# Eight heads share one PSUM bank of attention values, in 18 and 9 columns, with another item order

**Trace summary.** The page is one execution under the profiler, slowest core; times in us unless marked ns, Lnnn a source line. Parts: engine busy times, 40 slices in busy tenths (PEclk is TensorE's granted clock), DMA queues, the critical chain, the costliest instruction groups (busy, mean ns, idle before and its releaser), DMA issues.

```text
span 486.6 us, 8482 instructions; the slowest of 8 cores (480.4 to 486.7 us)
## 1 busy us (share of the span) xinstructions
PE 432.9 (89%) x3082; PEld 185.9 (38%) x3082; DVE 331.4 (68%) x597; ACT 264.1 (54%) x386; POOL 137.7 (28%) x224
## 2 busy tenths in 40 slices
PE   6698868588989899999999979999999999989992
PEld 5355533333444543544444344334333323222121
DVE  3898598978787875663646367778778676676132
ACT  4653233267877775545254436412222787879972
POOL 4366550002243350200220423464343213030011
PEclk9976558879999999999999988999999999999998
DMA  7765529720503000000000451766152100000000
GB/s 197 265 195 165 163 84 289 265 68 3 121 15 67 4 1 1 2 3 0 0 1 0 134 127 57 200 205 150 34 170 84 64 4 1 2 1 2 2 22 22
DMA packets 30512, 38.81 MB, mean 80 GB/s; under 512 B 3516, under 2 KB 24896, under 8 KB 29568
## 3 DMA queue, kind: packets, MB, share of 16 engines
q1 hardware_dynamic: 29416, 37.76, 27.1%
q10 hardware_dynamic: 1056, 0.52, 0.4%
HBM read 27.98 MB, written 10.09 MB: 78 GB/s over the span
## 4 chain that ended last, share of the span: by engine, by line
PE 46%; issue 7%; ACT 6%; DVE 5%; POOL 3%; POOLq 0%; DVEq 0%; ACTq 0%
PE PS L623 7%; PE PS L743 5%; PE PS L819 5%; PE PS L808 4%; PE PS L756 4%; PE PS L597 4%; PE PS L809 4%; ACT probs L939 3%; PE PS L570 3%; PE PS L554 2%; DVE nmax L1124 2%; PE PS L710 1%; PE PS L549 1%; PE PS L777 1%; PE PS L745 1%
## 5 line engine op out<-in xcount | busy, mean ns | idle before, releaser
L1124 DVE TENSOR_REDUCE nmax<-PS 128x2 f32<-128x1024 f32 (+3 forms) x152 | 171.7, 1162 | 30.7 <-PE PS L584 16.6
L939 ACT ACTIVATE probs<-PS 128x1024 f32<-128x1024 f32 (+1 forms) x160 | 142.9, 940 | 56.0 <-DVE PS L1141 38.4
L570 PE MATMUL PS<-kst,qst 48*128 48x512 bf16 (+3 forms) x384 | 64.6, 356 | 14.6 <-ACT probs L939 7.6
L597 PE MATMUL PS<-qst,kst 50*128 50x512 bf16 (+3 forms) x384 | 55.9, 342 | 7.7 <-ACT probs L939 3.5
L623 PE MATMUL PS<-probs,vb 128*9 128x512 f32 (+3 forms) x512 | 55.2, 514 | 2.6 <-ACT probs L939 1.5
L1440 POOL TENSOR_SCALAR_AFFINE_SELECT probs<-probs 128x256 f32<-128x256 f32 x64 | 25.2, 407 | 83.3 <-ACT probs L939 82.7
L1141 DVE TENSOR_TENSOR PS<-PS,biasT 128x512 f32<-128x512 f32 x64 | 36.6, 623 | 11.7 <-PE PS L597 11.5
L1329 POOL TENSOR_TENSOR st<-st,const 128x4 f32<-128x4 f32 x34 | 23.6, 704 | 73.8 <-ACT zb L952 49.1
L570 PEld LDWEIGHTS PS<-kst,qst 48*128 48x128 bf16 x384 | 19.7, 98 | 54.8 <-issue 16.7
L597 PEld LDWEIGHTS PS<-qst,kst 50*128 50x128 bf16 x384 | 15.7, 95 | 57.5 <-ACT probs L939 19.9
L1457 POOL TENSOR_TENSOR t<-t,biasT 128x512 f32<-128x512 f32 x22 | 27.8, 1267 | 32.7 <-DVE t L1305 25.5
(11 more groups left out here) (256 smaller groups left out, 597.6 us busy)
## 6 DMA issues: line engine op xcount, KB each, us to landing
biasT<-scratch_weights SPq DMA_DIRECT2D x64, 128.0 KB, 3.4
qst<-scratch_parts SPq DMA_DIRECT2D x24, 192.0 KB, 3.5
kst<-scratch_parts SPq DMA_DIRECT2D x24, 192.0 KB, 4.5
biasT<-in_rel_t SPq DMA_DIRECT2D x2, 1024.0 KB, 11.4
scratch_parts<-q SPq DMA_DIRECT2D x5, 384.0 KB, 4.2
scratch_parts<-k SPq DMA_DIRECT2D x5, 384.0 KB, 2.5
scratch_parts<-q SPq DMA_DIRECT2D x5, 256.0 KB, 3.2
scratch_parts<-k SPq DMA_DIRECT2D x5, 256.0 KB, 2.3
```

The costliest lines, as they stand in the source:

```text
L570: mm = nc.tensor.matmul(PS[:, place + i, c - keys:c], stack_of(m.qst, i)[:, s, hl // 2, qt * 128:(qt + 1) * 128], stack_of(m.kst, i)[:, s, ...
L597: mm = nc.tensor.matmul(PS[:, ring + i, c:c + T - q0], stack_of(m.kst, i, ROWS + MAX_PARTS)[:, u % 2, hl // 2, kt * 128:(kt + 1) * 128], s ...
L939: act.activation(probs[:, n % 4, :, 0:w], PS[:, r:r + 2, 0:w], ACT.Exp, scale=1.0 if a == 0 else RSQ8).then_inc(free, 2)
L1124: dve.tensor_reduce(m.nmax[:, s, qt].rearrange("p (n i) -> p i n", i=2) [:, :, heads[0] // 2:heads[-1] // 2 + 1], PS[:, place:place + 2, 0 ...
```

**Old kernel.**

| | before |
|---|---|
| time, median of 3 | 490.72 us (489.77 to 490.75) |
| span of the profiled execution, slowest core | 486.6 us |
| spans of the 8 cores | 480.4 to 486.7 us |
| TensorE busy | 432.9 us (89%) |
| VectorE / ScalarE / GpSimd busy | 331.4 / 264.1 / 137.7 us |
| mean granted TensorE clock, slowest core | 0.934 |
| TensorE busy from 110 to 160 / 400 to 450 / 450 to 487 us | 44.96 of 50 / 47.89 of 50 / 25.32 of 37 us |
| ScalarE busy in the same three stretches | 37.39 / 41.62 / 22.91 us |
| transposes of `oq` (L710), share of the chain that ended last | 1.4% |

**Task.**

```python
# attention 0: causal, with a bias by relative distance
scores = q @ k.T / sqrt(8) + rel[:, clip(i - j, 0, 128)]
y0 = softmax(causal(scores)) @ v @ Wo.T
# attention 1: causal, rotary q and k, k and v from a latent of 64 features
y1 = softmax(causal(rope(q) @ rope(k).T / sqrt(8))) @ v @ Wo.T
# attention 2 (second layer): not causal, q scaled by a metric
y2 = softmax((q * g) @ k.T / sqrt(8)) @ v @ Wo.T
```

**Change tried.** The bank `PVT` now holds eight heads, and it is copied, transposed and divided once per unit instead of once per group: 12 `fin` items take the place of 24. Each column tile has the places of two heads. Group 1 comes first, and its matmuls take 18 columns of weights: the 9 of the group 0 head and the 9 of its own, so that rows 9 to 17 of the tile hold its result and rows 0 to 8 the product of its probabilities with the other head's values. Group 0 follows with 9 columns and starts rows 0 to 8 anew. The two heads of a tile must then be neighbours in the value tensor, so the columns of the value weights and the rows of the output weights are permuted on the host (`octets`). The reciprocal of a `fin` covers 32 sums per partition instead of 16, and two multiplications follow it, one for each group. The string `TURNS` is new: it has 12 turns of the values' streams fewer, and its items stand in another order.

```diff
--- before.py
+++ after.py
@@ -69,12 +69,12 @@
 
 def score_items(u):
 
-    return [("st", u, g, pair, s) for g in range(2) for s in range(len(steps_of(UNITS[u][0]))) for pair in range(2)]
+    return [("st", u, g, pair, s) for g in (1, 0) for s in range(len(steps_of(UNITS[u][0]))) for pair in range(2)]
 
 
 def value_items(u):
 
-    return sum(([("pv", u, g, s) for s in range(len(steps_of(UNITS[u][0])))] + [("fin", u, g)] for g in range(2)), [])
+    return [("pv", u, g, s) for g in (1, 0) for s in range(len(steps_of(UNITS[u][0])))] + [("fin", u)]
 
 
 
@@ -92,13 +92,13 @@
 TURNS = (
...
 )
@@ -136,7 +136,7 @@
 
 MASKED_TILES = {item: n for n, item in enumerate(i for i in TILES if UNITS[i[2]][0] == 1)}
 BIASED = {item: n for n, item in enumerate(i for i in TILES if UNITS[i[2]][0] == 0)}
-QUADS = {item: n for n, item in enumerate(i for i in ORDER if i[0] == "pv" and i[4] == 0)}
+OCTETS = {item: n for n, item in enumerate(i for i in ORDER if i[0] == "pv" and i[3:] == (1, 0))}
 
 WEIGHTED = positions(["comb"])
 FINS = [i for i in ORDER if i[0] == "fin"]
@@ -170,8 +170,8 @@
 PLACES, BEFORE_MIXTURE = bank_places()
 
 
-def quad_of(b, u, g):
-    return QUADS[("pv", b, u, g, 0)]
+def octet_of(b, u):
+    return OCTETS[("pv", b, u, 1, 0)]
 
 
 def silu_place(n):
@@ -312,7 +312,7 @@
         oq = sb("oq", [128, T])
         const = sb("const", [128, len(CONSTANTS), TT])
         spare = sb("spare", [128, 2 * SPARES + 1])
-        rcp = sb("rcp", [128, 2, TT, 4])
+        rcp = sb("rcp", [128, 2, TT * 4, 2])
 
         mem = [Memory(sb, b) for b in range(BATCHES)]
 
@@ -382,13 +382,13 @@
         def copied_by(item):
 
             last = len(steps_of(UNITS[item[2]][0])) - 1
-            return None if item[4] < last else "vector" if item[2] in VALUES_ON_VECTOR else "scalar"
+            return None if item[3:] != (0, last) else "vector" if item[2] in VALUES_ON_VECTOR else "scalar"
 
         def copy_values(engine, item):
-            quad = quad_of(*item[1:4])
-            if quad:
-
-                engine.wait_ge(sem["full"], FULL[FINS[quad - 1]] + 1)
+            octet = octet_of(*item[1:3])
+            if octet:
+
+                engine.wait_ge(sem["full"], FULL[FINS[octet - 1]] + 1)
             for pair in range(2):
                 tile = TILES[("st",) + item[1:4] + (pair, item[4])]
                 engine.wait_ge(sem[f"probs_used{tile % 4}"], tile // 4 + 1)
@@ -507,7 +507,7 @@
                     load_weights(b, item[2] + PLACES_OF_WEIGHTS)
                 elif kind == "mrow":
                     load_max(b, item[2])
-                elif kind == "st" and item[2] < 2 and item[3:] == (1, 1, len(CAUSAL_STEPS) - 1):
+                elif kind == "st" and item[2] < 2 and item[3:] == (0, 1, len(CAUSAL_STEPS) - 1):
 
                     sp.wait_ge(sem["full"], FULL[item] + 1)
                     load_stack(b, item[2] + 2, 2)
@@ -605,9 +605,9 @@
                 _, b, u, g, s = item
                 a, hf = UNITS[u]
                 v = mem[b].va if a == 0 else mem[b].vb
-                quad = quad_of(b, u, g)
-                if s == 0 and quad:
-                    pe.wait_ge(sem["pv_free"], quad)
+                octet = octet_of(b, u)
+                if (g, s) == (1, 0) and octet:
+                    pe.wait_ge(sem["pv_free"], octet)
                 for pair in range(2):
                     item = ("st", b, u, g, pair, s)
                     if a == 1:
@@ -620,7 +620,9 @@
                     q0 = first_query(a, kt)
                     for j in range(4):
                         tile = TILES[("st", b, u, g, j // 2, s)] % 4
-                        mm = nc.tensor.matmul(PVT[32 * j:32 * j + DH + 1, q0:T], v[:, kt, 8 * hf + 4 * g + j, :],
+                        h = 8 * hf + 2 * j
+                        mm = nc.tensor.matmul(PVT[32 * j:32 * j + (DH + 1) * (g + 1), q0:T],
+                                              v[:, kt, h:h + g + 1, :].rearrange("p h c -> p (h c)"),
                                               probs[:, tile, j % 2, c:c + T - q0], start=(kt == 0),
                                               stop=(kt == last), tile_position=(0, 32 * j))
                         if n == len(steps) - 1 and j % 2:
@@ -696,7 +698,7 @@
                     mm.then_inc(sem["full"], 1)
                 elif kind == "st":
                     u = item[2]
-                    if item[3:] == (0, 0, 0):
+                    if item[3:] == (1, 0, 0):
                         pe.wait_ge(e[f"nmax{u % 2}"], (u // 2 + 1) * LOADED_MAX)
                         if u == 0:
                             pe.wait_ge(sem["ones"], 16 * 4)
@@ -704,7 +706,7 @@
                 elif kind == "pv":
                     values(item)
                 elif kind == "fin":
-                    pe.wait_ge(sem["pv_free"], quad_of(b, item[2], item[3]) + 1)
+                    pe.wait_ge(sem["pv_free"], octet_of(b, item[2]) + 1)
                     bank = claim_bank(item)
                     for t in range(TT):
                         mm = nc.tensor.transpose(bank[:, t * 128:(t + 1) * 128], rows_of(oq, t), ident[:])
@@ -1146,16 +1148,20 @@
                 elif kind == "fin":
                     a, hf = UNITS[item[2]]
                     bank, free = bank_of(item)
-                    quad = bank.rearrange("p (t j c) -> p t j c", t=TT, j=4)
+                    octet = bank.rearrange("p (n c) -> p n c", c=32)[:, :, 0:2 * (DH + 1)]\
+                        .rearrange("p n (g c) -> p n g c", g=2)
                     n = FINS.index(item)
                     if n >= 2:
                         freed(dve, FINS[n - 2])
-                    sums = rcp[:, n % 2].unsqueeze(3)
-                    step(dve.reciprocal(sums, quad[:, :, :, DH:DH + 1]))
-                    c0 = 64 * hf + 32 * item[3]
-                    dve.tensor_tensor(token_outputs(m, a)[:, :, c0:c0 + 32].rearrange("p t (j d) -> p t j d", d=DH),
-                                      quad[:, :, :, 0:DH], sums.broadcast_to((128, TT, 4, DH)),
-                                      ALU.mult).then_inc(free, 2)
+                    sums = rcp[:, n % 2]
+                    step(dve.reciprocal(sums.unsqueeze(3), octet[:, :, :, DH:DH + 1]))
+                    heads = token_outputs(m, a)[:, :, 64 * hf:64 * hf + 64].rearrange("p t (j g d) -> p t j g d", j=4, g=2)
+                    for g in range(2):
+                        last = dve.tensor_tensor(heads[:, :, :, g],
+                                                 octet[:, :, g, 0:DH].rearrange("p (t j) d -> p t j d", t=TT),
+                                                 sums[:, :, g].rearrange("p (t j) -> p t j", t=TT).unsqueeze(3)
+                                                 .broadcast_to((128, TT, 4, DH)), ALU.mult)
+                    last.then_inc(free, 2)
                 elif kind == "wo":
                     a = item[2]
                     bank, free = bank_of(item)
@@ -1470,9 +1476,11 @@
     i = {k: np.asarray(v) for k, v in x.items()}
     t = lambda w: w.T
     swap = np.array([h * DH + (d + DH // 2) % DH for h in range(H) for d in range(DH)])
+    octets = np.array([(8 * hf + 4 * g + j) * DH + d for hf in range(2) for j in range(4) for g in range(2) for d in range(DH)])
     pad = lambda v, n=128: np.concatenate([v, np.zeros(n - v.shape[0], f)])
     mq = t(i["L0_ffn_Wq"])
     uk = t(i["L0_ffn_Wuk"])
+    wv, wo = (lambda w: t(w)[:, octets]), (lambda w: t(w)[octets])
     stack = lambda *w: con(np.stack(w, 1))
     tiles = lambda w: con(w.reshape(-1, 128, w.shape[-1]).transpose(1, 0, 2))
     w2 = t(i["L1_attn_W2"])
@@ -1498,10 +1506,10 @@
     cos, sin = np.cos(ang).astype(f), np.sin(ang).astype(f)
     sq = np.arange(128)
     return i["L0_attn_x"], dict(
-        w0=stack(*(t(i["L0_attn_" + n]) for n in ("Wq", "Wk", "Wv", "Wo"))),
-        w1=con(np.concatenate([mq, mq[:, swap], t(i["L0_ffn_Wdkv"]), t(i["L0_ffn_Wo"])], 1)),
-        w1k=stack(uk, uk[:, swap], t(i["L0_ffn_Wuv"])),
-        w2=stack(*(t(i["L1_attn_" + n]) for n in ("Wq", "Wk", "Wv", "Wo")), w1[:, :128], w1[:, 128:],
+        w0=stack(t(i["L0_attn_Wq"]), t(i["L0_attn_Wk"]), wv(i["L0_attn_Wv"]), wo(i["L0_attn_Wo"])),
+        w1=con(np.concatenate([mq, mq[:, swap], t(i["L0_ffn_Wdkv"]), wo(i["L0_ffn_Wo"])], 1)),
+        w1k=stack(uk, uk[:, swap], wv(i["L0_ffn_Wuv"])),
+        w2=stack(t(i["L1_attn_Wq"]), t(i["L1_attn_Wk"]), wv(i["L1_attn_Wv"]), wo(i["L1_attn_Wo"]), w1[:, :128], w1[:, 128:],
                  w2[:128], w2[128:]),
         m0_up=con(t(i["L0_ffn_W1"].reshape(HID0, D)).reshape(D, HT, 128)),
         m0_down=tiles(i["L0_ffn_W2"].transpose(0, 2, 1).reshape(HID0, D)),
```

More of the change, by code:

```diff
@@ L94 @@
 TURNS = (
[L95 to L101, removed]
+    "cccCccCcccCCmCcmmmcCmmCmcmmccMmmMCMmCMMMCMMCssmmMmmmMmCsspmMmpsMsmmMMsMsCMMssppmsMMmpMMsSMSpSSMmSPSP"
+    "SSSPpSMmPSSmPsmsPmsmmsspmsspsMpmPsmspsMsmpSSMMpSmmmSPSpSMPSSmPSmMSPSMSMPsmsPMsmspsmMspspsPsMspsmMMsp"
```

(5 more changed lines are left out.)

**Effect.** The edit cost 1.2% of the run time.

With the change the kernel takes 495.8 us (median of 4, 495.1 to 497.16), beside 490.25 us for the kernel before on the same chip (median of 4, 488.73 to 490.75). The ratio is 1.0122, with a 95% interval of 1.0094 to 1.015: slower by 1.2%, where 1.3% faster was forecast. Some executions in this study were disturbed and much longer; the ratios leave them out, the medians and ranges given beside them do not.

What follows compares the result with a forecast made beforehand. TensorE was taken to bound the kernel where the change acts (busy 47.98 of 50 us from 160 to 210 us). The sum 5.5 + 1.1 + 0.4 - 0.6 = 6.4 us less than 490.72 gave 484.3 us, range 480 to 489.5.

Steps and rivals of the forecast that it cites:

- The gain forecast, 6.6 us of TensorE time and 5.5 us of it on the path: On TensorE, twelve hand-overs fewer, each 0.55 us of four transposes, remove 6.6 us; 5.5 us of it shortens the kernel.
- the ten hand-overs, of twelve, that were counted in full: About ten of the twelve removed hand-overs were said to lie in stretches where TensorE is the limit: 5.5 us.
- The waits for copies, 1.1 us: TensorE's waits for the ScalarE copy ahead of transposes, 2.2 us, should halve: 1.1 us less.
- The 18 columns at no cost: Half of the value matmuls load 18 weight columns instead of 9; eight over 512 queries still take 1.05 us.
- The longer last hand-over, 0.6 us for two batches: The last hand-over holds a second division of 0.29 us, for two batches: 0.6 us more.
- the 0.4 us hoped for near the end: Near the end, where exponentials set the pace, less ScalarE work (6.0 us) and VectorE work (3.1 us) saves 0.4 us.
- The other side: New item order feeds TensorE worse; both attention layers wait some 8 us longer for exponentials and maxima: 492.5 us; slower 0.09.

**Why the prediction was wrong.**

Times by stretch count the 160 exponentials on ScalarE and are medians of the eight cores of one profiled execution. A hand-over is the copy of the bank, the four transposes and the division.

**The main cause.** A PSUM bank shared by eight heads is held until both groups of four heads of a unit are done. In the kernel before, the groups of the two batches alternated in the first part, biased ones of one batch with masked ones of the other. With the shared bank they must come unit by unit. The sum of the prediction had no term for that: it put it at nothing. The kernel before, with its own layout and all its 24 hand-overs, its groups dealt out unit by unit and one hand-over moved by three items, took 494.34 us beside 489.32 us: a ratio of 1.0099 (1.0063 to 1.0135), where the change has 1.0122 (1.0094 to 1.015). Its loss lay between the 1st and the 36th exponential, 67.2 us for 62.7. With the shared bank added to that, the ratio was 1.0101. The same alternation put back, with the bank shared in the later units only, gave 62.5 us there and a ratio of 1.0011, the same time as before within its interval. The last step from there to the change is the new item order, from 1.0101 to 1.0122, which is within the intervals.

**How it costs, as the traces show it.** A biased tile (scores of two heads of the attention that adds a bias) goes from TensorE over VectorE, which adds the bias, to ScalarE; a masked one goes to ScalarE at once. With the groups dealt out unit by unit in the places of before, twelve biased tiles of batch B in a row took the place of six biased and six masked. At nearly the same granted clock (0.99 for 1.00) and with the same busy time on TensorE, VectorE and ScalarE within 0.3 us, the stretch from the 12th to the 36th exponential took 32.1 us for 28.6, and ScalarE waited 6.7 us for bias adds instead of 4.1. In its biased half VectorE was busy 16.1 of 18.5 us, for 11.1 of 14.0 before; in its masked half, 6.9 of 13.7 us, for 11.8 of 14.6. That the bias add is what makes the alternation worth having was read from this and not tried by itself, for example by leaving bias adds out. The Trainium skill, in Perfetto Trace Analysis, section Optimization Strategy, says that where the most-contended engine changes over time, interleaving the regimes may improve the kernel; the runs agree, with 4.8 us lost when such interleaving is given up (0.0099 of 489.32).

**Where the changed kernel itself loses.** Its own order spreads the loss differently: 35.8 us for 33.2 from the 1st to the 12th exponential, 30.4 for 29.3 to the 36th, and 53.4 for 50.4 to the 72nd. The biased half is long there too, 16.5 us for 14.0 with VectorE busy 14.5, and the masked half short, 13.4 for 14.6 (one core of each). But ScalarE's waits for bias adds between the 12th and the 36th are not longer than before, 2.7 us for 4.1 on that core. So the unit-by-unit sequence is shown to be enough for a loss of this size; that it is the whole reason in the changed kernel, with its other order, is argued and not shown.

**The granted clock.** TensorE stood at 1.2 GHz instead of 2.4 for 35.7 us between the 1st and the 36th exponential, and for 19.9 us before. With the units dealt out next to each other it was 25.5 us, and cores with 7 us more at half clock took 33.8 us where one without took 32.1, so 7 us cost 1.7. The Trainium skill, in TensorE: Matmul & The Clock Gate, section Terms, puts the penalty at the throttled time times (1 - K/N), here a half; in this stretch, where TensorE is busy 23.6 of 32.1 us, it was a quarter. With the bank shared in the old order, 10.5 us more at half clock (36.0 us) came with only 0.8 us more (68.0 for 67.2). By these two prices the 15.8 us that the change adds cost 1.2 to 3.8 us of its 4.3, an estimate: in the changed kernel the clock may carry most of the loss up to the 36th exponential, or less than a third. Why it is low for longer there was not tried.

**The gain forecast, 6.6 us of TensorE time and 5.5 us of it on the path.** This is the term of the sum that was mis-sized. The removal took place, but TensorE was not the limit for all of the ten hand-overs, of twelve, that were counted in full. Of the 24 hand-overs five lay between the 1st and the 36th exponential, where TensorE is busy 48.3 of 62.7 us, and six more in the next stretch, where it is busy 46.1 of 50.4; six of the twelve that went were in these two. The prediction read the stretch from 160 to 210 us alone, and said that TensorE's share falls only from 450 us on; from 60 to 160 us it had idle time too (the stretch, then the busy times of PE, PEld, DVE, ACT and POOL, and the clock):

```profile
60.00:110.00 50.00, 36.05 (x436) 15.71 (x440) 44.47 (x61) 23.51 (x30) 5.65 (x8) 0.76 0.57 171
110.00:160.00 50.00, 44.96 (x662) 19.58 (x655) 41.26 (x56) 37.39 (x50) 17.42 (x45) 1.00 0.24 50
```

With the unit-by-unit sequence in both, twelve hand-overs and the shared bank took 1.0101 of the time of before, and 24 hand-overs 1.0099: no difference that can be measured, though the intervals, some 2 us to either side, leave room for a small one. From the 36th to the 155th exponential, with nine hand-overs fewer, TensorE's busy time fell by 3.4 us (321.6 to 318.2), 0.4 us each where 0.55 was forecast, and the span by 1.1 us (335.1 to 334.0). That is a third, and uneven: from the 36th to the 72nd TensorE was busy 1.3 us less and the stretch was 0.2 us longer; behind the 72nd, where it is busy 97%, 2.1 us less work gave 1.3 us.

**The waits for copies, 1.1 us.** They went, and more than said: no ScalarE copy stands among TensorE's waits ahead of transposes on the slowest core, where there had been 2.2 us; those for VectorE's copies fell from 1.7 to 1.2 us. How much of the span that is, the runs do not tell apart from the rest.

**The 18 columns at no cost.** Right: eight value matmuls over 512 queries take 1.05 us with either number, and the load of the weights 97 ns for 89. The Trainium skill, in TensorE: Matmul & The Clock Gate, section LDWEIGHTS, gives the columns divided by 1.2 in ns, by which nine more are an estimated 7.5 ns; the trace has 8.

**The longer last hand-over, 0.6 us for two batches, and the 0.4 us hoped for near the end.** The first is right in kind: the reciprocal takes 0.36 for 0.26 us and the two divisions 0.49 for 0.29, 0.3 us for each hand-over. The second does not show. After the 155th exponential the change takes 22.4 us for 21.2, with 9.1 us at half clock for 5.6.

**The other side.** The prediction named a new item order that feeds TensorE worse in both attention layers, 8 us of added waits and 492.5 us, and gave slower a chance of 0.09. The direction was there and the size nearly (67.0 for 62.7 and 53.4 for 50.4 us, 7.3 us together, and all of it in the first layer), but it was treated as an accident of the new order. By the runs most of it can come from the change itself: the diff replaces one claim of the bank for each group by one for each unit, and the order of before could be seen to alternate within units. Behind the 72nd exponential, where the gain was to come, the change is 0.6 us longer, 0.7 us shorter and, at the end, 1.2 us longer.

**What stays open.** The new order loses a further 3.0 us between the 36th and the 72nd exponential, where the old order with the shared bank loses 0.2; all eight cores have TensorE at half clock there for 6.8 us or more, and one of them had it before, for 2.9 us. Cores with 10.2 us of it took 54.4 to 54.6 us and those with 6.8 took 53.2 to 53.4; by that, an estimate, the clock accounts for some 2.4 of the 3.0 us. Which items cause it was not tried. In the total it does not show: the ratios 1.0122 and 1.0101 do not differ beyond their intervals.

**What to carry to other kernels.**

A buffer that is shared more widely is held longer, and that fixes the order of whatever fills it. Before counting the copies saved, list the sequence in which the parts now claim the buffer, and see whether the new grain forbids an interleaving that keeps two engines fed; here nine hand-overs fewer gained 1.1 us by the traces, and the lost alternation cost 4.8. Removed work on a busy engine is worth less than its duration: here nothing in a stretch where the engine was busy 91%, and 1.3 of 2.1 us where it was busy 97%. So read the busy share of each stretch in which removed work lies, and not of one. And when a static order has to be changed for a test, keep the places of the items and change one thing in them, since transposes put only two items behind their group's last matmuls waited 14.0 us for the copies, where the tuned places waited 2.2.

**What the runs showed of the hardware.**

The unexpected part is how the granted clock differs between cores of one execution at the same work. With the units dealt out next to each other, seven cores had 7.3 to 7.9 us at half clock between the 12th and the 36th exponential and took 33.8 us, and one had 0.7 us and took 32.1, although from the 1st to the 12th all needed 33.2 to 33.4 us. Such a core is a control for the clock that no extra run has to pay for. Half clock also hides small gains: from the 95th to the 155th of the 160 exponentials, cores of the kernel before took 194.2 us with none of it and 199.0 us with 10.2 us of it, a spread of 4.8 us, more than the 2.2 us that four hand-overs fewer were to give there.
